# Compressed-interaction tower: order of ScalarE's first diagonals, placing of the id spreads and of the W2 load, and a table split by two subtractions

**Trace summary.** How to read it: one execution, slowest core, us unless ns; L and a number is a source line. 1 busy time by engine, 2 the same in 40 slices (tenths; PEclk the granted TensorE clock), 3 DMA queues, 4 the chain that set the end, 5 groups by cost and what they waited for, 6 DMA issues and landing times.

```text
span 261.9 us, 6156 instructions
## 1 busy us (share of the span) xinstructions
PE 252.7 (96%) x2532; PEld 247.6 (95%) x2532; DVE 189.1 (72%) x370; ACT 173.7 (66%) x398; POOL 167.5 (64%) x175
## 2 busy tenths in 40 slices
PE   7999994999899999999999999999999999999996
PEld 7989994999899999999999999999999999999995
DVE  7979899806997999089939992999299938970000
ACT  4687169368666776677667766776677667766413
POOL 4778877777777777777777777777777776000000
PEclk9999999589999999999999999999999999999999
DMA  7770001656200210021002100201011002000100
GB/s 197 261 179 11 10 13 27 95 106 109 55 15 13 40 16 14 16 39 15 13 15 41 14 15 13 36 18 17 13 29 25 15 13 38 7 0 3 21 7 0
DMA packets 17403, 10.35 MB, mean 40 GB/s; under 512 B 6665, under 2 KB 16848, under 8 KB 17248
## 3 DMA queue, kind: packets, MB, share of 16 engines
q1 hardware_dynamic: 10960, 7.14, 10.1%
q0 software_dynamic: 5376, 2.76, 8.7%
q10 hardware_dynamic: 1040, 0.07, 0.3%
HBM read 9.28 MB, written 0.68 MB: 38 GB/s over the span
## 4 chain that ended last, share of the span: by engine, by line
PE 92%; DMA 3%; ACT 2%; issue 2%; POOL 0%; SPq 0%; POOLq 0%
PE ring L618 38%; PE z_bank L652 19%; PE h_bank L675 6%; PE hot_p L603 5%; PE ring L588 3%; PE ring L663 3%; PE z_bank L542 3%; PE ring L644 3%; PE ring L667 3%; PE ring L665 3%; DMA gram_rows<-early 2%; PE ring L632 2%; PE h_bank L682 2%; ACT early L715 1%; PE ring L561 1%
## 5 line engine op out<-in xcount | busy, mean ns | idle before, releaser
L308 POOL DMA_INDIRECT rows_e<-in_tbl_dram,ids_all x168 | 166.7, 992 | 53.5 <-issue 50.6
L618 PEld LDWEIGHTS ring<-block_e,pairs 128*80 128x80 f32 (+1 forms) x1024 | 98.9, 177 | 5.3 <-issue 5.2
L618 PE MATMUL ring<-block_e,pairs 128*80 128x44 f32 (+1 forms) x1024 | 99.9, 265 | 3.7 <-issue 3.7
L465 DVE TENSOR_TENSOR pairs<-emb_p,emb_t 128x512 f32<-128x512 f32 (+1 forms) x48 | 63.2, 1345 | 0.3
L652 PE MATMUL z_bank<-early,cubic_w 128*128 128x128 f32 x496 | 57.2, 276 | 0.0
L652 PEld LDWEIGHTS z_bank<-early,cubic_w 128*128 128x128 f32 x496 | 56.0, 192 | 0.0
L766 ACT ACTIVATE early<-ring 128x432 f32<-128x432 f32 x64 | 33.9, 530 | 18.9 <-PE ring L618 17.8
L456 DVE STREAM_TRANSPOSE emb_t<-rows_e 128x256 f32<-128x256 f32 (+3 forms) x48 | 15.6, 350 | 39.7 <-DMA rows_e<-in_tbl_dram,ids_all 39.0
L749 ACT ACTIVATE block_e<-emb_t 32x256 f32<-32x256 f32 x64 | 42.0, 656 | 1.4
L772 ACT ACTIVATE early<-ring 64x160 f32<-64x160 f32 x64 | 19.0, 296 | 20.1 <-PE ring L618 19.7
L465 DVE TENSOR_TENSOR pairs<-hot_p,emb_t 128x800 f32<-128x800 f32 (+1 forms) x32 | 27.8, 912 | 0.3
(11 more groups left out here) (90 smaller groups left out, 257.9 us busy)
## 6 DMA issues: line engine op xcount, KB each, us to landing
rows_e<-in_tbl_dram,ids_all POOLq DMA_INDIRECT x168, 2.4
cin<-gram_rows SPq DMA_DIRECT2D x6, 312.5 KB
early<-in_L_rec_W_dram SPq DMA_DIRECT2D x1, 1664.0 KB, 7.1
wt<-in_W_top_dram SPq DMA_DIRECT2D x2, 512.0 KB
gram_rows<-early SPq DMA_DIRECT2D x8, 80.0 KB
pairs<-in_tbl_dram SPq DMA_DIRECT2D x5, 125.0 KB
gram<-gram_rows SPq DMA_DIRECT2D x8, 56.0 KB
early<-in_L_rec_W_dram SPq DMA_DIRECT2D x1, 338.0 KB
```

The costliest lines, as they stand in the source:

```text
L308: nc.gpsimd.indirect_dma_start(out=rows_e[:, k % 2, f * K:(f + 1) * K], out_offset=None, in_=tables[f], in_offset=bass.IndirectOffsetOnAxi ...
L465: nc.vector.tensor_tensor(dst, in0, in1, ALU.mult).then_inc(pairs_ready, 1)
L618: mm = nc.tensor.matmul(bank[0:rows, to:to + Q * cols], pairs[:, u, b, r0:r0 + rows], view(block_flat[u], b * Q * QS + f0, [QS, Q], [1, co ...
```

**Timings so far.**

| what | us |
|---|---|
| median of 3 runs (lowest, highest) | 264.42 (263.93, 265.16) |
| profiled execution, its span | 263.77, 261.9 |
| mean granted TensorE clock | 0.987 |
| busy: PE, DVE, ACT, POOL | 252.7, 189.1, 173.7, 167.5 |
| 168 gathers (L308): busy, idle before them | 166.7, 53.5 |
| splitting of the five tables on DVE | from 16.74 to 22.50 |
| issue of six id spreads (L245) on the SP queue | from 43.62 to 61.17 |
| W2 load (1664 KB), issue at, time to landing | 2.80, 7.1 |
| ids load (104 KB), issue at, time to landing | 0.74, 3.1 |

**Computes.**

```python
# x0: (1024, 26, 32), row ids[:, f] of each of 26 embedding tables
e = stack([tbl_f[ids[:, f]] for f in range(26)], axis=1)
def _cin_layer(x_prev, x0, W, b):
    return jnp.einsum('bik,bjk,hij->bhk', x_prev, x0, W) + b[None, :, None]
x1 = _cin_layer(e, e, W1, b1)          # W1 (128, 26, 26)
x2 = _cin_layer(x1, e, W2, b2)         # W2 (128, 128, 26)
z = jnp.sum(jnp.concatenate([x1, x2], axis=1), axis=-1)     # (1024, 256)
h = jnp.concatenate([z, dense_ctx], axis=1)                 # (1024, 272)
h = jnp.maximum(h @ W_top1 + b_top1, 0.0)                   # (1024, 512)
h = jnp.maximum(h @ W_top2 + b_top2, 0.0)                   # (1024, 256)
y = h @ W_top3                                              # (1024, 1)
```

**Modification.** ScalarE makes the four diagonals of half 0 in one go and the T diagonals behind one more copy of weights; half 1's come after the last copies, and moments of half 0 wait for the first eight only. The spreads of ids for tiles 2 to 7 are issued one per tile, behind the gram loads, and no longer all at once. W2 is loaded from ScalarE's queue as its first transfer, into memory of `cubic_w`. The split into bf16 parts is read as the upper halves of f32 words, with two subtractions in place of three casts and two subtractions. The ones of `block_e` are set by tile, one-hot matrices of later tiles lie in `cin`, and the warm-up matmuls go from 8, 4, 12 to 8, 2, 4 and 16 (the last ahead of tile 1).

```diff
--- before.py
+++ after.py
@@ -33,6 +33,7 @@
 
 
 
+
     RUNS = [(17, 2, 1), (21, 3, 2)]
     PICKED = [f + step * i for f, n, step in RUNS for i in range(n)]
     NX, CH, PARTS = len(PICKED), 8, 3
@@ -82,26 +83,19 @@
             return ctx.enter_context(nc.semaphore(name))
 
 
-        early = sb("early", [P, (1 + NF + GT // 2 + GT) * P + NX * CH * P // 2])
+        early = sb("early", [P, (1 + NF + GT // 2 + GT) * P])
         w1_raw = early[:, 0:NF * NF]
-        w2_raw = early[:, NF * NF:NF * NF + NF * H]
-        w2_t = early[:, NF * NF + NF * H:NF * NF + 2 * NF * H]
+        w2_t = early[:, NF * NF:NF * NF + NF * H]
         m1 = early[:, 0:L1 * P]
         m2 = early[:, L1 * P:(L1 + NC2) * P]
         ms = early[:, (L1 + NC2) * P:(L1 + NC2 + GT) * P]
-        hot_at = (L1 + NC2 + GT) * P
-
-        hot_rest = early[0:XP, hot_at:hot_at + NX * CH * P // 2].bitcast(BF16)
-        assert hot_at + NX * CH * P // 2 >= NF * NF + 2 * NF * H
         pairs = sb("pairs", [P, UNITS, UB, RS])
 
         odd = pairs[:, UNITS // 2:].rearrange("p u b r -> p (u b r)")
-        raw, left = odd[0:XP, 0:NX * CH * K], odd[0:XP, NX * CH * K:2 * NX * CH * K]
-        ids_first = odd[0:XP, 2 * NX * CH * K:2 * NX * CH * K + 2 * NX * P]
-        hot_first_at = 2 * NX * CH * K + 2 * NX * P
-        hot_first = odd[0:XP, hot_first_at:hot_first_at + NX * CH * P // 2].bitcast(BF16)
-        assert hot_first_at + NX * CH * P // 2 <= UNITS // 2 * UB * RS
-        parts = sb("parts", [XP, NX * CH, PARTS * K], BF16)
+        ids_first = odd[0:XP, 0:2 * NX * P]
+        hot_first = odd[0:XP, 2 * NX * P:2 * NX * P + NX * CH * P // 2].bitcast(BF16)
+
+        parts = sb("parts", [XP, PARTS, NX * CH * K])
         row_i = sb("row_i", [XP, CH], I32)
         row_f = sb("row_f", [XP, CH])
         ids_f = sb("ids_f", [P, NX, TILES])
@@ -110,9 +104,11 @@
         cin = sb("cin", [P, NF * RW])[:]
 
         ids_rest = cin[0:XP, 0:(TILES - 2) * NX * P]
+        hot_rest = cin[0:XP, (TILES - 2) * NX * P:(TILES - 2) * NX * P + NX * CH * P // 2].bitcast(BF16)
         w1_sym = sb("w1_sym", [P, RW])[:]
         gw_rows = sb("gw_rows", [P, G0 + G1])[:]
         cubic_w = sb("cubic_w", [P, NV, H])
+        w2_raw = cubic_w[:].rearrange("p v h -> p (v h)")[:, 0:NF * H]
         gram_w = sb("gram_w", [P, 3, H])
         gram = sb("gram", [P, 2, P])
         rows_e = sb("rows_e", [P, 2, NF * K])
@@ -146,6 +142,13 @@
         def view(base, off, *dims):
             return bass.AP(base.tensor, base.offset + off, [list(base.ap[0])] + [list(d) for d in dims])
 
+
+        upper = parts[:].rearrange("p j r -> p (j r)").bitcast(BF16)
+        BIG = 1
+
+        def upper_part(j):
+            return view(upper, j * NX * CH * K * 2 + BIG, [2, NX * CH * K])
+
         pairs_flat = [pairs[:, u].rearrange("p b r -> p (b r)") for u in range(UNITS)]
         block_flat = [block_e[:, u].rearrange("p b q f -> p (b q f)") for u in range(UNITS)]
         emb = emb_t[:].rearrange("p s b -> p (s b)")
@@ -218,9 +221,9 @@
         N_CONSTS = 1 + len(RUNS)
         N_W1, N_GW = 21, 3
         N_FOLD, N_FOLD_T, N_FOLD_CROSS = 35, 16, 17
-        WARM_UP = (8, 4, 12)
+        WARM_UP = (8, 2, 4, 16)
         N_UNUSED = 4
-        N_SPLIT, N_RUNS = 5, len(RUNS)
+        N_SPLIT, N_RUNS = PARTS - 1, len(RUNS)
 
         def rotations(n, d):
 
@@ -252,9 +255,8 @@
             sp.dma_start(w1_raw, w1.rearrange("h i j -> h (i j)")).then_inc(w1_in, 16)
             sp.dma_start(bias_in[:, 0:1], b1.rearrange("(h a) -> h a", a=1)).then_inc(b_in, 16)
             sp.dma_start(bias_in[:, 1:2], b2.rearrange("(h a) -> h a", a=1)).then_inc(b_in, 16)
-            sp.dma_start(w2_raw, w2.rearrange("h i l -> h (i l)")).then_inc(w2_in, 16)
             for x, f in enumerate(PICKED):
-                sp.dma_start(raw[:, x * CH * K:(x + 1) * CH * K],
+                sp.dma_start(parts[:, 0, x * CH * K:(x + 1) * CH * K],
                              tables[f].rearrange("(p c) k -> p (c k)", c=CH)).then_inc(raw_in, 16)
             sp.wait_ge(drained, F_IDS + 1)
             sp.dma_start(ids_rows, ids_t[:]).then_inc(ids_out, 16)
@@ -273,17 +275,16 @@
                 sp.wait_ge(y_ready, k + 1)
                 sp.dma_start(out[batch(k), :].rearrange("b a -> a b"), y_sb[:, k % 2, :]).then_inc(y_out[k % 2], 16)
 
-
             sp.wait_ge(ids_out, 16)
-            sp.wait_ge(drained, F_M0)
-            for k in range(2, TILES):
-                spread_ids(sp, k, ids_rest[:, (k - 2) * NX * P:(k - 1) * NX * P])
             for k in range(TILES):
                 sp.wait_ge(drained, half_end(k, 1))
                 sp.dma_start(singles, ms[N_AU:R2].rearrange("p (t b) -> p t b", b=P)).then_inc(gram_out, 16)
                 sp.wait_ge(gram_out, k * 16 + 16)
                 sp.dma_start(gram[0:G0, 0, :], rows[0:G0, :]).then_inc(gram_in, 16)
                 sp.dma_start(gram[N_AU:G1, 1, :], rows[G0:GT * T0, :]).then_inc(gram_in, 16)
+                if k + 2 < TILES:
+
+                    spread_ids(sp, k + 2, ids_rest[:, k * NX * P:(k + 1) * NX * P])
                 if k:
                     store(k - 1)
             store(TILES - 1)
@@ -400,31 +401,22 @@
                 nc.vector.memset(view(pairs[:].rearrange("p u b r -> p (u b r)"), at, [RS, 2 * UB]),
                                  1.0).then_inc(init_ready, 1)
 
-            def init():
-                dve.wait_ge(zeroed, UNITS // 2)
-                dve.wait_ge(odd_zeroed, UNITS // 2)
-                blocks = block_e[:].rearrange("p u b q f -> p (u b q f)")
+            def ones(tile):
+                dve.wait_ge(odd_zeroed if tile else zeroed, UNITS // 2)
+                blocks = block_e[:, 2 * tile:2 * tile + 2].rearrange("p u b q f -> p (u b q f)")
                 for q in range(Q):
-                    nc.vector.memset(view(blocks[q * K:(q + 1) * K], q * QS, [Q * QS, UNITS * UB], [QS - 1, 2]),
+                    nc.vector.memset(view(blocks[q * K:(q + 1) * K], q * QS, [Q * QS, 2 * UB], [QS - 1, 2]),
                                      1.0).then_inc(init_ready, 1)
-                ones_row(0)
-                dve.wait_ge(init_ready, N_INIT)
-
-            def part(j):
-                return parts[:, :, j * K:(j + 1) * K]
+                ones_row(tile)
+                dve.wait_ge(init_ready, (tile + 1) * N_INIT)
 
             def split_tables():
                 dve.wait_ge(raw_in, NX * 16)
-                values, rest = (t.rearrange("p (c k) -> p c k", k=K) for t in (raw, left))
-                copy(part(0), values, split)
-                dve.wait_ge(split, 1)
-                nc.vector.tensor_tensor(rest, values, part(0), ALU.subtract).then_inc(split, 1)
-                dve.wait_ge(split, 2)
-                copy(part(1), rest, split)
-                dve.wait_ge(split, 3)
-                nc.vector.tensor_tensor(values, rest, part(1), ALU.subtract).then_inc(split, 1)
-                dve.wait_ge(split, 4)
-                copy(part(2), values, split)
+                for j in range(PARTS - 1):
+                    if j:
+                        dve.wait_ge(split, j)
+                    nc.vector.tensor_tensor(parts[:, j + 1, :], parts[:, j, :], upper_part(j),
+                                            ALU.subtract).then_inc(split, 1)
 
             def one_hot(k):
 
@@ -520,7 +512,7 @@
                 products_t(k, 1)
 
             one_hot(0)
-            init()
+            ones(0)
             cells_unused()
             split_tables()
             fold_weights()
@@ -528,7 +520,7 @@
             one_hot(1)
 
             dve.wait_ge(hot_ready, 2 * CH)
-            ones_row(1)
+            ones(1)
             for k in range(1, TILES):
                 make_tile(k)
                 if k + 1 < TILES:
@@ -536,10 +528,10 @@
 
         @block.tensor
         def _(pe):
-            def warm_up(n):
+            def warm_up(n, bank=z1_bank):
 
                 for _ in range(n):
-                    nc.tensor.matmul(z1_bank, ident[:], ident[:], start=True, stop=True)
+                    nc.tensor.matmul(bank, ident[:], ident[:], start=True, stop=True)
 
             def ring_bank(n):
                 if n >= 4:
@@ -601,14 +593,15 @@
                 for x in range(NX):
                     for c in range(CH):
                         mm = nc.tensor.matmul(hot_p[:, x * PARTS * K:(x + 1) * PARTS * K],
-                                              hot[:, (c * NX + x) * P:(c * NX + x + 1) * P], parts[:, x * CH + c, :],
+                                              hot[:, (c * NX + x) * P:(c * NX + x + 1) * P], 
+                                              view(upper, (x * CH + c) * K * 2 + BIG, [NX * CH * K * 2, PARTS], [2, K]),
                                               start=(c == 0), stop=(c == CH - 1))
                 mm.then_inc(hot_full, 1)
 
             def moments(k, h):
                 u = k % 2 * 2 + h
-                if h == 0:
-                    pe.wait_ge(diag_ready, k * DIAG + DIAG)
+
```

(22 more changed lines are left out.)

**Predicted.** Past the first batch tile, TensorE was taken to bound the kernel, with GpSimd's gathers barely ahead. Of the gain 2.6 us was kept, less 0.4 for W2: 264.4 - 2.2 = 262.2 us, range 260.2 to 264.9.

**After the run.** Slower: a run takes 2.0% more time than it did.

The changed kernel takes 271.58 us (median of 4, 268.58 to 273.31), against 264.79 us for the kernel before (median of 4). The ratio is 1.0195, with a 95% interval of 1.0139 to 1.025: slower, by about 2%. The profiled execution took 271.42 us, its span 269.6 us against 261.9.

A forecast was written before the change was run, and what follows sets the result against it.

The forecast's parts named there:

- W2 beside the ids: At the start: W2's 1.66 MB leaves together with the ids the gathers wait for; 0.4 us taken off the gain.
- The other side: At the start: W2's rows hold up the ids by 4 us, tile 7 waits, 265.8 us; chance of slower 0.11.
- the gap and the slow clock at tile 0: TensorE at tile 0: 3.7 us idle and slow moments go, 3.7 + 15.2 - 12.1, about 6.8 us.
- the gathers cap the gain: At tile 7: half 0 made at 226.8, taken at 229.40, so only 2.6 us of lead can be kept.
- tile 1 start at 67.5 us: TensorE at tile 1: gathers land at 57.5, not 61.08; start near 67.5 instead of 71.3, 3.8 us earlier.
- the table split: Ahead of the folding: the shorter split helps little, since the folding waits for ScalarE's copies; no size given.
- the moved spreads: Ahead of tile 1: with the six spreads of ids moved, its gathers land at an estimated 57.5 instead of 61.08.

**Why the prediction was wrong.**

**The cause of the outcome: W2 beside the ids.** The forecast of 262.2 us took off 0.4 us from the gain for W2's load leaving together with the ids. That is the term that failed: measured, it was worth 7.2 us (271.58 us with W2 first, 264.36 us with W2 in its old place and all else of the change kept). The ids took 8.2 us to land instead of 3.1, and the first of 168 gathers started at 9.17 us instead of 4.15. Moving this load alone, in the kernel before, made it 8.4 us slower (273.64 against 265.28 us). Putting it back alone, in the changed kernel, turned the change's loss (ratio 1.0195) into a gain (ratio 0.9917, interval 0.9875 to 0.996). Holding W2 on ScalarE's queue until the ids had landed also took the loss away (264.88 us), so it is the time of the issue and not the queue. How W2's transfer delays that of the ids was not measured.

The Trainium skill, page "DMA: Bandwidth & Descriptors", section "Issuing engines are not separate DMA queues", says that transfers run on the same 16 DMA engines and interleave whichever engine issued them. The trace agrees: ids and W2, issued from two queues at 0.74 us, landed 8.2 and 7.0 us later. The same page's section "Queues, rings and completion order" has each DMA engine take turns between queues by whole packets. No run here shows the turns.

**The other side was named, with too small a price.** The forecast had as its strongest rival that W2 holds up the ids by 4 us, ending at 265.8 us. The delay was 5.0 us, but that sum kept the gain at tile 0 and let only the last tile wait. In fact tile 7 did not wait at all. VectorE had made its first half at 232.69 us and TensorE took it at 237.06:

```profile
230.94 1.75 DVE L457 TENSOR_TENSOR pairs<-hot_p,emb_t 128x800 f32<-128x800 f32 x2
```

The loss came earlier. The ids gate TensorE's own chain as well: the spreading of ids, W2's transposes and the weights come 6.7 us later, as the contraction with W1 shows, first before, then changed:

```profile
16.57 9.04 PE L588 MATMUL ring<-w_sym,early 128*128 128x224 f32 x52 [0.55 <-ACT early L715]
```

```profile
23.23 9.04 PE L580 MATMUL ring<-w_sym,early 128*128 128x224 f32 x52 [0.52 <-ACT early L710]
```

Of this, 4.2 us are TensorE's first matmul on the ids (9.33 instead of 5.09 us) and 2.2 us the slower matmuls that spread them, whose cause stays open (see the last section). Tile 0's moments started at 48.41 instead of 45.60 us, and everything gained there was spent before the sums of tile 0, which started at 62.35 us in both kernels. The warm-up behind them, over by 73.8 us, was not what tile 1 waited for: VectorE finished its products at 74.20, since its rows had landed late. Tile 1 starts 3.3 us later. With W2's load alone moved in the kernel before, the contraction with W1 started at 25.05 us, 8.5 us late, and the whole kernel was 8.4 us late: there TensorE's chain carries the entire loss.

**The rest of the profile's loss is a late gather.** One gather of tile 4 took 7.06 us to land; TensorE waited 2.54 us and then worked at half the granted clock, 1.6 us more. A spread of ids had been issued 0.05 us ahead of it. Whether that spread held it up is open: in other tiles gathers issued beside a spread landed in 3.9 us at most. The late start made this wait longer: the gather was issued 5.1 us later than in the kernel before (146.24 against 141.11), while TensorE was free for tile 4 only 3.5 us later (153.72 against 150.22). By these numbers the same late landing in the kernel before would have kept TensorE waiting for some 0.9 us, an estimate. This is one profiled execution; how often such a landing comes is not known.

**Right: the gap and the slow clock at tile 0.** The forecast had them vanish, worth 6.8 us of TensorE's time and less at the end. They did: in every run with the new order TensorE waited at most 1.30 us ahead of tile 0, and the matmuls of its moments took about 12.4 us. With the old order of diagonals put back alone (W2's load held until the ids had landed in both), a gap of 3.78 us and a granted clock of 0.50 came back and the time rose from 264.88 to 269.55 us.

The Trainium skill, page "TensorE: Matmul & The Clock Gate", section "Part 1: The HAM clock gate (the "warmup" mystery)", calls the throttled clock the default, from which activity releases. The trace agrees: with the warm-up ahead of tile 1 left out, TensorE waited 5.54 us, and its granted clock was 0.50 at the end of the wait and in tile 1's first matmuls, that is 1.2 GHz.

**Right in kind, not in place: the gathers cap the gain.** The forecast let only 2.6 us of lead survive, since gathers run barely ahead, and had the cap at tile 7. With W2 back in its place, tile 1 waited 1.64 us for VectorE, which had waited for rows, and tile 2 another 1.40 us; tile 7 was ready at 228.03 us, 1.1 us before TensorE took it. The gain was 0.83% of 265.5, or 2.2 us, by the ratio, and 1.2 us between the medians; that it comes near the forecast's 2.6 is in part luck, as the cap lay elsewhere. The forecast had tile 1 start at 67.5 us; it started at 69.30, because its first rows were transposed at 58.18 us and not at 57.5, and because VectorE then waited 1.18 us more for its T rows, until 66.22 us.

**As the trace has it: the table split is worth little.** It went from 5.8 to 3.0 us on VectorE, and the folding behind it waited for ScalarE's copies for 2.06 us in the changed kernel. No run isolates it.

**Missing: what the moved spreads do.** The forecast saw in them only traffic beside the gathers. With W2's load held until the ids had landed and the spreads issued at once again, their issue blocked the sync engine's queue until 62.5 us and the gram's store behind them was slow, so TensorE waited 7.10 us for the gram of tile 0, and the kernel took 272.97 us against 264.88. In the kernel before, tile 0's moments ended at 60.8 us, just as the queue came free at 61.2, and TensorE waited 0.83 us for the gram.

**What to carry to other kernels.**

Before a large load is moved to the very start, ask which small load gates the most work. Issue the large one later on the same queue, or only once the small one is there: both worked here. A second queue gave no protection. Follow the small load to every engine that waits for it: here it gated the gathers and also the weights on TensorE. If an engine is the second limit with a pace close to the first (here 168 gathers, one every 1.25 us or so), an early start of the other engine is mostly given back: tile 0 was 4.1 us earlier and the kernel 1 to 2 us faster.

**What the runs showed of the hardware.**

The ids' 104 KB took 3.1 us to land with W2's 1,664 KB issued 2.06 us behind them on the same queue, 3.0 us with W2 held until they had landed, and 8.2 us with W2 issued at the same moment from another queue. W2's own load hardly changed: 7.1 us in the first case and 7.0 us in the last. A granted clock of 1.00 did not always mean full speed: in the changed kernel the 20 matmuls that spread the ids took 4.63 us against 2.44 before, in a stretch whose granted clock reads 1.00. The three runs with W2 held, the same program up to that point, had 2.44, 4.63 and 4.63 us, so the late ids need not be the cause; it stays open. The windows of these matmuls (stretch, length, PE busy, PEclk, DMA share, GB/s), of the run with W2 held and spreads by tile, then of the one with spreads at once, where matmuls that cross from one window into the next are counted in both:

```profile
6.00:9.00 3.00, 2.44 (x20) 1.00 0.92 311
```

```profile
6.00:9.00 3.00, 2.70 (x12) 1.00 0.90 307
9.00:16.00 7.00, 1.93 (x10) 1.00 0.96 288
```
